# Moving the softplus series of a bidirectional Mamba-2 block from VectorE to GpSimd, with single idle products and new step orders

**Profiler page.** One profiled execution on the slowest core, in us unless ns is written; L12 is line 12 of the kernel. 1 busy time (PEld: TensorE's weight loads), 2 busy tenths in 40 slices (PEclk: granted clock), 3 DMA queues, 4 the chain that ended last, 5 costly groups with the idle time before them and its releaser, 6 DMA issues.

```text
span 157.4 us, 2640 instructions; the slowest of 8 cores (153.5 to 157.4 us)
## 1 busy us (share of the span) xinstructions
PE 143.5 (91%) x747; PEld 101.0 (64%) x747; DVE 128.8 (82%) x278; ACT 106.0 (67%) x171; POOL 98.0 (62%) x120
## 2 busy tenths in 40 slices
PE   7989676989997689999989999989999999985789
PEld 2459554857875367746654768557677779862473
DVE  1686799999999989948589999992897789999821
ACT  3066988999999999999697915679983242320120
POOL 5152999987863002984452787689989995555130
PEclk9999999999999999999999999999999999999556
DMA  4999930000000000000000000000000000000001
GB/s 126 218 277 314 330 135 6 0 0 2 0 2 4 2 0 0 0 0 4 4 5 3 0 0 6 0 2 0 4 0 0 0 0 0 4 2 2 33 33 67
DMA packets 2894, 6.25 MB, mean 40 GB/s; under 512 B 576, under 2 KB 1344, under 8 KB 2880
## 3 DMA queue, kind: packets, MB, share of 16 engines
q1 hardware_dynamic: 2880, 6.08, 12.9%
HBM read 5.51 MB, written 0.52 MB: 38 GB/s over the span
## 4 chain that ended last, share of the span: by engine, by line
PE 38%; DVE 9%; POOL 9%; issue 7%; ACT 1%; DVEq 0%; POOLq 0%; ACTq 0%
PE bank L769 7%; PE bank L631 5%; PE bank L841 5%; PE bank L888 3%; PE bank L817 3%; PE bank L760 3%; PE bank L825 2%; POOL space_a L1559 2%; PE bank L624 2%; PE bank L794 2%; PE bank L804 2%; PE bank L807 2%; POOL space_n L1553 1%; POOL space_x L1546 1%; PE bank L785 1%
## 5 line engine op out<-in xcount | busy, mean ns | idle before, releaser
L631 PE MATMUL bank<-xnh,wih 128*128 128x512 f32 (+1 forms) x50 | 19.2, 384 | 5.1 <-DVE space_o L1073 3.1
L1539 POOL TENSOR_TENSOR space_o<-space_o,tap 128x512 f32<-128x512 f32 x11 | 14.8, 1345 | 7.6 <-ACT tap L1370 4.8
L631 PE MATMUL bank<-xnh,wil 128*128 128x512 f32 (+1 forms) x50 | 18.0, 359 | 0.0
L631 PE MATMUL bank<-xnl,wih 128*128 128x512 f32 (+1 forms) x50 | 17.9, 359 | 0.0
L841 PEld LDWEIGHTS bank<-space_x,space_a 128*128 128x128 f32 x128 | 15.2, 192 | 2.3 <-issue 1.9
L1356 ACT ACTIVATE bank<-bank,cb 128x512 f32<-128x512 f32 x21 | 15.6, 755 | 0.2
L841 PE MATMUL bank<-space_x,space_a 128*128 128x64 f32 x128 | 15.3, 273 | 0.0
L631 PEld LDWEIGHTS bank<-xnh,wih 128*128 128x128 f32 x50 | 9.4, 188 | 9.1 <-issue 7.4
L1073 DVE SCALAR_TENSOR_TENSOR bank<-space_a,cb,bank 128x512 f32<-128x512 f32 x18 | 13.2, 742 | 0.0
L1102 DVE TENSOR_TENSOR space_x<-bank,wl 128x512 f32<-128x512 f32 x12 | 8.1, 689 | 4.5 <-PE bank L769 3.6
L769 PE MATMUL bank<-space_x,btl 128*128 128x512 f32 x24 | 11.6, 599 | 0.1
(11 more groups left out here) (215 smaller groups left out, 402.9 us busy)
## 6 DMA issues: line engine op xcount, KB each, us to landing
space_x<-x_light SPq DMA_DIRECT2D x2, 512.0 KB, 9.2
cb<-cblock SPq DMA_DIRECT2D x1, 640.0 KB, 10.7
space_o<-w_in_t SPq DMA_DIRECT2D x1, 520.0 KB, 10.4
space_x<-x_light SPq DMA_DIRECT2D x2, 256.0 KB, 3.8
space_o<-w_in_t SPq DMA_DIRECT2D x1, 512.0 KB, 6.7
xo<-x_own SPq DMA_DIRECT2D x1, 512.0 KB, 10.9
wo<-w_out_t SPq DMA_DIRECT2D x1, 512.0 KB, 9.8
out<-space_a SPq DMA_DIRECT2D x4, 128.0 KB, 1.7
```

The lines of the kernel that those rows point to most:

```text
L631: done = pe.matmul(place, left[a](kk), right[b](kk), start=(at == 0), stop=(at == len(pairs) - 1))
L1539: g_.tensor_tensor(conv_of(k), conv_of(k), tap[:, i % 2, :], ALU.add).then_inc(pool_conv_done, 1)
```

**Old kernel.**

| | before |
|---|---|
| median time of 3 runs | 159.4 us |
| the profiled execution's own time | 159.24 us |
| its span, slowest core | 157.4 us |
| spans of all cores | 153.5 to 157.4 us |
| TensorE matmul busy | 143.5 us (91%), 747 instructions |
| VectorE busy | 128.8 us (82%), 278 |
| ScalarE busy | 106.0 us (67%), 171 |
| GpSimd busy | 98.0 us (62%), 120 |
| shares of the chain that ended last | TensorE 38%, VectorE 9%, GpSimd 9%, issue 7%, ScalarE 1% |

**Task.**

```python
def mamba2(x, W_in, conv_w, conv_b, dt_bias, A_log, Dskip, norm_w, W_out):
    z, xBC, dt = jnp.split(x @ W_in.T, [512, 512 + 768], axis=-1)
    xBC = silu(depthwise_causal_conv(xBC, conv_w, conv_b))        # 4 taps
    xs, Bm, Cm = jnp.split(xBC, [512, 640], axis=-1)
    dt = softplus(dt + dt_bias)                                   # (b, l, 8 heads)
    A = -jnp.exp(A_log)
    y = ssd(xh * dt[..., None], dt * A, Bm, Cm)                   # chunks of 128 tokens
    y = y + Dskip[None, None, :, None] * xh
    y = y.reshape(b, l, 512) * silu(z)
    y = y * rsqrt(mean(y * y, axis=-1, keepdims=True) + 1e-5) * norm_w
    return y @ W_out.T

# x: (2, 2048, 256) float32
n = layernorm(x)
x = x + mamba2(n, ..., forward) + mamba2(n[:, ::-1], ..., reverse)[:, ::-1]
x = x + ffn(layernorm(x))    # blocks of 32 rounded to an fp6 grid, 256x256 weights likewise, plus bias
```

**Change tried.** The first two steps of the series (add 2, reciprocal) stay on VectorE. The others go to GpSimd as a new step `series`, where each fused multiply and add is split in two: 12 steps on VectorE become 17 on GpSimd. `keep_warm` issues one product instead of three, and its name stands 27 times in TensorE's list instead of 6 times (27 products instead of 18). The clearing of `cT` becomes a step of its own at the head of GpSimd's list. The lists of all four engines are in another order. Of the lists, those of TensorE and GpSimd are shown whole, VectorE's where the series stood, and ScalarE's is left out.

```diff
--- before.py
+++ after.py
@@ -109,66 +109,66 @@
 
 ORDER = {
     "tensor": """
-        keep_warm turn_xn keep_warm turn_xn project_half project_half project_x project_half project_x
-        project_x project_half project_x turn_xn project_x turn_xn project_dt project_x project_x turn_xn
-        turn_xn project_x project_dt project_x keep_warm project_x turn_xn turn_lb turn_xn project_x turn_xn
-        project_dt project_dt project_x turn_dt project_halo project_x turn_weights project_x project_x
-        project_x turn_lx project_x project_x turn_lx project_x turn_lb project_x cumulate project_x
-        project_z project_z project_z turn_lx turn_lx light_state light_state light_state light_state
-        turn_lx turn_lx turn_parts turn_lb turn_lx light_state light_state turn_lx turn_lx light_state
-        turn_lx light_state turn_lx turn_lx project_z light_state light_state front_x light_state
-        light_state front_e make_g front_x turn_ob diag_t front_e from_state to_state diag_m to_state
-        from_state diag_t front_x front_e diag_m front_e from_state diag_t front_e diag_m front_x front_e
-        diag_t to_state diag_m from_state turn_ob front_x make_g front_x front_x from_state to_state diag_t
-        diag_m front_e to_state front_e diag_t from_state diag_m to_state from_state diag_t diag_m turn_u
-        own_rows front_x from_state out_proj diag_t diag_m turn_u turn_u own_rows out_proj own_rows out_proj
-        turn_u own_rows out_proj turn_qd ffn turn_qd ffn turn_qd turn_qd ffn ffn keep_warm keep_warm
-        keep_warm""",
+        keep_warm turn_xn keep_warm keep_warm keep_warm keep_warm keep_warm keep_warm turn_xn keep_warm
+        keep_warm keep_warm keep_warm keep_warm project_half project_x project_half project_x project_half
+        project_x keep_warm project_half turn_xn keep_warm project_x turn_xn keep_warm keep_warm project_x
+        project_dt project_x project_x turn_xn project_x turn_xn keep_warm project_x keep_warm keep_warm
+        project_dt project_x turn_xn turn_xn turn_lb project_x project_dt project_dt turn_xn project_x turn_dt
+        project_x project_halo turn_weights project_x keep_warm project_x project_x keep_warm project_x
+        project_x turn_lx turn_lx project_x keep_warm project_x project_x project_z cumulate project_z turn_lb
+        project_z turn_lx turn_lx light_state light_state light_state light_state turn_lx turn_lx turn_parts
+        turn_lb turn_lx light_state turn_lx light_state light_state turn_lx turn_lx light_state project_z
+        turn_lx turn_lx light_state light_state turn_ob front_e keep_warm light_state light_state keep_warm
+        front_x make_g front_e from_state front_x diag_t front_x front_e diag_m to_state front_x from_state
+        front_e diag_t diag_m to_state front_e diag_t diag_m from_state front_e to_state diag_t diag_m
+        from_state turn_ob front_x front_x make_g from_state front_x diag_t to_state diag_m front_x from_state
+        diag_t to_state front_e diag_m front_e from_state to_state diag_t diag_m turn_u own_rows from_state
+        out_proj diag_t diag_m turn_u turn_u own_rows out_proj own_rows out_proj turn_u own_rows keep_warm
+        out_proj keep_warm turn_qd turn_qd ffn ffn turn_qd keep_warm turn_qd ffn ffn""",
     "vector": """
...
-        soften tap1 soften own_front soften tap2 soften soften tap1 soften own_front soften tap2 soften tap1
-        soften own_front soften tap1 soften tap2 soften tap2 soften sum_later tap0 sum_later sum_later
-        sum_later sum_later sum_later tap1 tap1 tap2 tap1 take_sums tap2 tap1 tap2 tap2 tap0 light_weight
-        weigh weigh weigh weigh tap1 tap2 weigh weigh take_parts weigh weigh weigh weigh take_state tap1
-        weigh tap1 weigh tap1 tap2 tap2 take_state xs_dt tap1 make_m xs_dt tap0 decayed_yo new_state tap2
-        make_y make_m decayed_yo tap1 tap1 tap2 new_state xs_dt make_y tap2 make_m tap2 tap0 tap0 decayed_yo
...
+        tap2 tap1 tap0 tap1 tap2 tap2 take_dt take_lo abs_dt tap1 soften own_front soften tap1 tap2 tap2 tap0
+        tap1 tap2 tap1 own_front tap2 tap1 tap1 tap2 tap2 tap1 tap0 constants tap2 tap1 tap2 sum_later
+        sum_later sum_later sum_later sum_later sum_later tap1 tap1 tap2 take_sums tap2 tap0 light_weight
+        weigh weigh weigh weigh weigh weigh take_parts weigh tap1 weigh tap2 weigh weigh take_state weigh tap1
+        tap1 weigh tap1 tap2 tap2 take_state xs_dt make_m decayed_yo xs_dt tap0 tap2 tap1 tap1 tap2 tap0
...
     "scalar": """
...
     "gpsimd": """
-        fills group_rstd group_rstd weight_low group_rstd normalise weight_low weight_low tap0_add
-        group_rstd tap0_add normalise tap0_add tap0_add weight_scale group_rstd normalise weight_scale
-        tap0_add weight_scale tap0_add weight_scale tap0_add tap0_add tap0_add parts tap0_add parts fill_er
-        tap0_add parts tap0_add parts tap0_add parts tap0_add tap0_add tap0_add pool_center pool_center
-        pool_center tap0_add decayed_inputs decay_state decayed_inputs decay_state gate rms_mean rms_pow
-        tap0_add gate tap0_add decayed_inputs decay_state rms_mean gate rms_pow norm_u decay_state rms_mean
-        rms_pow decayed_inputs norm_u gate decayed_inputs rms_mean decay_state rms_pow gate decayed_inputs
-        rms_mean norm_u rms_pow norm_u decay_state gate gate rms_mean rms_pow rms_mean rms_pow tail_var
-        tail_pow add_bias gate rms_mean rms_pow tail_var add_bias tail_pow tail_var tail_pow dequant_mul
-        tail_var tail_pow dequant_mul dequant_mul add_bias add_bias""",
+        clear_parts fills group_rstd group_rstd weight_low group_rstd normalise weight_low group_rstd
+        weight_low tap0_add tap0_add normalise tap0_add weight_scale tap0_add group_rstd normalise tap0_add
+        weight_scale weight_scale tap0_add weight_scale tap0_add series series series series tap0_add series
+        series series series series series series tap0_add series series series series series series tap0_add
+        tap0_add parts tap0_add parts parts parts parts fill_er tap0_add tap0_add tap0_add tap0_add
+        pool_center pool_center tap0_add decay_state pool_center decayed_inputs tap0_add decayed_inputs gate
+        decay_state rms_mean rms_pow gate tap0_add decayed_inputs norm_u decay_state rms_mean gate rms_pow
+        decay_state norm_u rms_mean decayed_inputs rms_pow gate decayed_inputs rms_mean norm_u rms_pow gate
+        decay_state rms_mean decayed_inputs rms_pow norm_u gate decay_state rms_mean rms_pow gate rms_mean
+        tail_var rms_pow tail_pow add_bias gate rms_mean rms_pow tail_var tail_pow tail_var dequant_mul
+        tail_pow tail_var tail_pow dequant_mul dequant_mul add_bias add_bias add_bias""",
 }
@@ -620,8 +620,7 @@
             def keep_warm(i):
 
                 after_holder(wide_bank)
-                for _ in range(3):
-                    pe.matmul(wide_bank[:].rearrange("p (t c) -> p t c", t=Q), zeros, wide_zeros, start=True, stop=True)
+                pe.matmul(wide_bank[:].rearrange("p (t c) -> p t c", t=Q), zeros, wide_zeros, start=True, stop=True)
 
             def products(place, left, right, last=True):
 
@@ -998,34 +997,13 @@
                 v.scalar_tensor_tensor(sp[:, 1, :], sp[:, 0, :], -1.0, sp[:, 0, :], ALU.mult, ALU.max).then_inc(absdt_made, 1)
 
             def soften(i):
-                x, u, w, s, s2 = sp[:, 0, :], sp[:, 1, :], sp[:, 2, :], sp[:, 3, :], sp[:, 4, :]
-                terms = len(LOG_TERMS)
+                u, w = sp[:, 1, :], sp[:, 2, :]
                 dve.wait_ge(expdt_made, 1)
                 need(dve, soft_step, i)
                 if i == 0:
-                    last = v.tensor_scalar(w, u, 2.0, None, ALU.add)
-                elif i == 1:
-                    last = v.reciprocal(w, w)
-                elif i == 2:
-                    last = v.tensor_tensor(s, u, w, ALU.mult)
-                elif i == 3:
-                    last = v.tensor_tensor(s2, s, s, ALU.mult)
-                elif i == 4:
-                    last = v.tensor_scalar(w, s2, FIRST_TERM, None, ALU.mult)
-                elif i < 5 + terms:
-                    last = v.scalar_tensor_tensor(w, w, LOG_TERMS[i - 5], s2, ALU.add, ALU.mult)
-                elif i == 5 + terms:
-                    last = v.scalar_tensor_tensor(w, w, 1.0, s, ALU.add, ALU.mult)
-                elif i == 6 + terms:
-                    last = v.tensor_scalar(s, x, 0.0, None, ALU.max)
-                elif i == 7 + terms:
-                    last = v.scalar_tensor_tensor(dts[:], w, 2.0, s, ALU.mult, ALU.add)
+                    v.tensor_scalar(w, u, 2.0, None, ALU.add).then_inc(soft_step, 1)
                 else:
-                    dve.wait_ge(consts_made, CONSTS)
-                    v.tensor_tensor(token_heads(asb[:], SETS), token_heads(dts[:], SETS),
-                                    over_tokens(amul[:], SETS), ALU.mult).then_inc(a_ready, 1)
-                    return
```

(84 more changed lines are left out.)

**Predicted.** The prediction took VectorE as the limit between 40 and 61 us, then an almost unbroken TensorE chain; TensorE's idle 2 us bounded the main gain. Its sum was 159.4 - 1.8 = 157.6 us, between 154.6 and 160.8 us.

**Outcome.** The edit cost 3.2% of the run time.

The kernel became slower: 164.3 us (median of 4 runs, 163.88 to 166.04) against 159.48 us for the kernel before on the same chip, ratio 1.0316, 95% interval 1.0264 to 1.0369.

What follows compares the result with a forecast made beforehand.

Steps and rivals of the forecast that it cites:

- the 3 us off VectorE: Softplus series after the reciprocal: 12 steps leave VectorE, starts about 0.25 us apart, so some 3 us go.
- TensorE's 2 us of idle time there: From 50 to 60 us: TensorE's idle time bounds the gain there to 1 to 2 us.
- the sum: Whole kernel: 159.4 - 1.8 = 157.6 us, with 1 to 2 us gained at 50 to 60 us and perhaps tenths in the tail.
- The length of the series on GpSimd: After the reciprocal: 17 GpSimd steps take 8.0 us, 10.6 us with two tap additions, done at 57.5 to 58.5 us.
- Their slack should mostly take up: Cumulative sums and coefficients come 1 to 2 us later; slack before the weighting at 65 us should mostly absorb it.
- The strong case against: GpSimd steps of 0.7 us, series end at 62 us, TensorE stopped 3 us, 162 us; slower by over 2% had 0.15.
- The idle products: 9 more, 0.3 us each, fall mostly into gaps; two inside the tail instead of nine behind it may return tenths.

**Why the prediction was wrong.**

Forecast were 157.6 us and a range of 154.6 to 160.8 us; measured were 164.3 us, ratio 1.0316. The main cause is the new order of the steps, above all behind the first light state (the first product that makes the state of a projected neighbour segment). With the old lists up to there, the series on VectorE as ever, and the new lists behind it, the kernel took 162.96 us (ratio 1.0217, interval 1.0143 to 1.0292). By the median core of the profiled execution its work behind the first light state took 3.4 us more than before; in the changed kernel it took 4.0 us more, of 4.6 us in all.

The front loses too, by less than its ratio says. With the new lists and the series on GpSimd up to the first light state and the old lists behind it, the kernel took 163.09 us (ratio 1.0194). But by the median core only 1.1 us of this stand ahead of the first light state, another 1.1 us where the old lists meet the new ones, and 1.6 us in the end of the kernel, which ran at half clock on more cores. So the two ratios are not two shares of the 3.2%, and they add up to more.

**What bounds the kernel, and the 3 us off VectorE: right in its place, and mostly lost behind it.** The prediction took VectorE for the limit from 50 to 60 us and TensorE's 2 us of idle time there as the most that could be won. In the changed kernel TensorE is busy for 9.88 of these 10 us, before for 8.02 us. But of the 1 to 2 us that the sum counted as won there, 0.4 us were left by the median core at the first light state: from the turned dt (dt transposed by TensorE, the input of the series) to there it took 26.3 us instead of 26.7 us. TensorE stood again ahead of the cumulative sums.

**The length of the series on GpSimd: too short.** It was put at 10.6 us with two tap additions, and took 13.7 us. The product of 160 columns was right (0.53 us for 0.50). The scalar steps with one operation took 0.62 us where 0.42 us had been estimated, and 0.16 us lay between most dependent steps, which the estimate left out. On VectorE such a product takes 0.33 us. The Trainium skill, in "GPSIMD Engine Reference", section 4.1, advises VectorE for elementwise work and puts GpSimd at about half its speed for two inputs; the trace agrees in direction, with 0.53 against 0.33 us. For one input that section calls GpSimd roughly line-rate; the steps with a single operation took 0.62 us here against 0.24 us on VectorE, and the measurement decides.

**"Their slack should mostly take up" the delay: half right.** The cumulative sums began 2.9 us later by the median core. TensorE stood 1.1 us ahead of them, but the first light state began only 0.6 us late. The strong case against, which the prediction gave as series steps of 0.7 us, an end at 62 us, a stop of TensorE of 3 us and 162 us in all, had the end of the series nearly right (61.1 us) and the stop too long. The time came out beyond that case with a stop a third as long, so the series was not where most was lost. And within the new lists the series is no loss against its old place: with it back on VectorE the kernel took 165.3 us (ratio 1.0325), and 28.1 us instead of 26.3 us from the turned dt to the first light state.

**The stop's second price, the clock, was missing.** On the slowest core of the changed kernel the clock went to its 1.2 GHz level after the 1.1 us stop, and six projection products came at 0.43 us instead of 0.23 us; it cost 1.6 us there. Seven of the eight cores had the same stop without the drop. But six profiled kernels had new lists and the series on GpSimd, and in each of them one to four cores fell to half clock between 63 and 67 us; in the three kernels with the series on VectorE no core did. So by these rows the late sums also cost time through the clock, on some of the cores. In the tail the granted clock was 1.00 on five cores of the kernel before, while every core of the changed one fell to half in or behind a wait of 3.1 us. That lengthened the tail of the median core and not that of the slowest one: 13.2 us, against 14.0 us before. The Trainium skill, in "TensorE: Matmul & The Clock Gate", section "What's actually happening", says that the gate has two levels and follows how busy TensorE has been; the rows agree, in the spacings of 0.43 and 0.23 us.

**The step that failed: the sum had no term for the new orders.** It priced the series and the idle products, and let every other stretch stand as it was, that is, it put the new lists of all four engines at nothing without a reason. From the first light state to the first own product the median core then took 25.4 instead of 23.4 us, the own chunks 40.2 instead of 39.1 us, and the end behind the last output projection 13.1 instead of 11.7 us. The first two came out at 25.4 and 39.8 us when only the lists behind the first light state were new, and at 25.5 and 39.8 us with the series on VectorE again and all lists new. So neither the series nor its place makes them. Ahead of the series, too, the new lists lose: the turned dt came 0.9 us later in the changed kernel and 1.2 us later in the one with a new front only, and in no profiled kernel with the new head did it come before 42.4 us, in none with the old head after 41.8 us.

**Which step of the new lists?** None was found that does it alone, of two that were tried. The most visible new wait, 1.7 us for 12 small transfers, went when the product behind it was moved back, but the kernel took 165.3 us (ratio 1.0363), and waits of 0.7, 0.6 and 0.5 us for VectorE and ScalarE came instead. With the tail in its old order it took 163.8 us (ratio 1.0265), a gain within the intervals.

**The idle products: not settled.** They were said to fall mostly into gaps and to give tenths back in the tail. Each took 0.38 us at full clock, where 0.3 us had been put, three of them stood in the tail where two had been counted, and the tail's clock got no better. With the old idle products put back, the single time was 164.8 us, which shows no gain and has no interval.

**Open stays** which steps in the new head make the turned dt late, and what the late sums cost by themselves. Moving the series back within the new lists changed VectorE's load together with the series' end (165.3 us, ratio 1.0325), and moving it in the old lists let VectorE stand for half of ten microseconds (166.7 us, ratio 1.038). Neither isolates the late end.

**What to carry to other kernels.**

Where a change gives all engines new orders, price the orders as a term of their own and let the range hold it: here they decided the sign, while the moved work filled TensorE's gap where that was forecast, and the stop behind it gave most of that back. Relief for a busy engine is worth what the chain behind it lets through; when a chain of dependent small steps moves to a slower engine, count each step with the time between steps, and ask which engine will stand in its fixed list at the end of it. A wait seen in the trace is not yet a cause: take it away alone, and see whether the next one takes its place. And when parts of two versions are joined, look at the stretches before the ratio: the seam and the clock add losses that belong to neither part.

**What the runs showed of the hardware.**

- On GpSimd a scalar step of 160 columns with two operations (multiply and add) took 0.33 us, and one with a single operation (add, or maximum) 0.62 us, in the same series on the same tile. Of its 17 steps five were of the slow kind and two of the fast one; the other ten were products.
- Each of the 12 transfers of 4 KB took SyncE's queue 0.68 us to issue: 8.8 us from the first to the end of the last, in both kernels, and this lies on the chain that ended last in the changed one (SPq 5%).
- The same stop of 1.1 us let TensorE's clock fall on one core and not on the seven others of one execution. In the other five profiled kernels with new lists and the series on GpSimd the clock fell in this place on two to four of the eight cores.
